# Scan stage of a fused block: half of the product with C on GpSimd in seven of sixteen states, second residual in TensorE's sum, its copy on ScalarE

### What is the reference?

```python
def _L0_attn_ref(x, ...):
    h = rmsnorm(x, w_norm1)
    z = h @ W_in.T
    z = z * jax.nn.sigmoid(h @ W_gate.T)
    # selective scan
    dt = softplus(dt_in @ W_dt.T + b_dt); A_bar = exp(dt[..., None] * A)
    Bx = (dt * z)[..., None] * Bm[:, :, None, :]
    h = associative_scan(h_t = A_bar_t * h_(t-1) + Bx_t)
    y = jnp.einsum('blds,bls->bld', h, Cm) + D_skip * z
    x = residual + y @ W_out.T
    hf = rmsnorm(x, w_ffn_norm)
    ffn = jax.nn.silu(hf @ W_gate_ffn.T) * (hf @ W_up.T) @ W_down.T
    return x + ffn
h = h + _L0_attn_ref(_layernorm(h, axis=-1), ...)
```

### Which lines change?

In seven states of sixteen (POOLED) VectorE scans the second half (492 elements) straight into hc instead of hs, and multiplies the first half only; GpSimd multiplies the second half in hc in place, in its next step, ahead of the next Bx. TensorE waits for that before its second product with the identity in such a state. The second residual is no longer added by VectorE: TensorE starts the down projection's sum with a product of the identity and x1, and ScalarE copies the sum to H.

```diff
+        POOLED = (0, 1, 2, 3, 5, 7, 8)
+        def pooled(i, s):
+            return i * len(POOLED) + sum(k < s for k in POOLED)
+        def rows_c(par, s):
+            return CL[:, s % GROUP, :] if par == 1 and s // GROUP == 3 else BC[:, s // GROUP, 1, s % GROUP, :]
 # sync, before a group of C rows is overwritten
                     sp.wait_ge(s_hc, old + 4)
+                    sp.wait_ge(s_hp, pooled(j - 1, 4))
 # tensor, post
                 if s == 14:
+                    pe.wait_ge(s_add, p + 1)
                     pe.wait_ge(s_av, p * 4 + 4)
                     for h in range(2):
                         if not is_last(p):
                             free(f"N{h}", p, other)
+                        pe.matmul(ps[0:S, wide(f"N{h}", p), 0:2 * D], ident[0:S, 0:S], x1[:, 2 * h:2 * h + 2, :], start=True, stop=False)
                         for q in range(2):
                             c = (2 * h + q) * S
                             for k in range(NF):
                                 mm = pe.matmul(ps[0:S, wide(f"N{h}", p), q * D:(q + 1) * D], av[:, k, c:c + S], wdn[:, k, :],
-                                               start=k == 0, stop=k == NF - 1)
+                                               start=False, stop=q == 1 and k == NF - 1)
 # tensor, add_y
                 for h in range(2):
+                    if h == 1 and s in POOLED:
+                        pe.wait_ge(s_hp, pooled(i, s) + 1)
                     mm = pe.matmul(ps[:, BANK_Y + h, 0:HALF], ident[:], f2(hc[:, s % LONG])[:, h * HALF:(h + 1) * HALF],
 # scalar, post
+                if s == 15:
+                    for h in range(2):
+                        act.wait_ge(s_dn, p * 2 + (h + 1))
+                        act.activation(H[:, bass.ds(p * G + 2 * h, 2), :].rearrange("p j c -> p (j c)"), ps[0:S, wide(f"N{h}", p), 0:2 * D], ACT.Copy).then_inc(s_H, 1)
 # vector, post
-                if s in (14, 15):
-                    h = s - 14
-                    if h == 0:
-                        v.wait_ge(s_add, p + 1)
-                    v.wait_ge(s_dn, p * 2 + (h + 1))
-                    v.tensor_tensor(H[:, bass.ds(p * G + 2 * h, 2), :], x1[:, 2 * h:2 * h + 2, :],
-                                    ps[0:S, wide(f"N{h}", p), 0:2 * D].rearrange("p (j c) -> p j c", j=2), ALU.add).then_inc(s_H, 1)
 # vector, scan
-                    at_least(v, s_hc if h else s_hm, i * STATE + t)
+                    at_least(v, s_hc if h or (t - 1) % STATE in POOLED else s_hm, i * STATE + t)
+                    direct = h == 1 and t % STATE in POOLED
+                    if direct:
+                        at_least(v, s_ys, i * STATE + (t - LONG + 1))
                     c = slice(h * HALF, (h + 1) * HALF)
-                    v.tensor_tensor_scan(hs[:, c], ps[:, BANK_A + h, 0:HALF], f2(Bx[:, t % RING])[:, c],
+                    v.tensor_tensor_scan((f2(hc[:, t % LONG]) if direct else hs)[:, c], ps[:, BANK_A + h, 0:HALF], f2(Bx[:, t % RING])[:, c],
                                          0.0, ALU.mult, ALU.add).then_inc(s_scan, 1)
 # vector, step
+                C, out = rows_c(par, s), f2(hc[:, s % LONG])
+                if s in POOLED:
+                    v.tensor_tensor(out[:, 0:N], hs[:, 0:N], C, ALU.mult).then_inc(s_hm, 1)
+                    v.tensor_tensor(out[:, N:HALF], hs[:, N:HALF], C[:, 0:HALF - N], ALU.mult).then_inc(s_hc, 1)
+                else:
+                    for a, b, done in ((0, 2, s_hm), (2, 3, s_hc)):
 # gpsimd, step
+                if s - 1 in POOLED:
+                    C, out = rows_c(par, s - 1), f2(hc[:, (s - 1) % LONG])
+                    g.wait_ge(s_scan, 2 * (i * STATE + s))
+                    g.tensor_tensor(out[:, HALF:2 * N], out[:, HALF:2 * N], C[:, HALF - N:N], ALU.mult)
+                    g.tensor_tensor(out[:, 2 * N:3 * N], out[:, 2 * N:3 * N], C, ALU.mult).then_inc(s_hp, 1)
                 if s == 10 and not last:
                     g.wait_ge(s_u, i + 2)
                 if not last or s + AHEAD < STATE:
                     inputs(i, par, s + AHEAD)
```

More of the change, by code:

```diff
@@ L822, in mamba @@
         s_w1 = sem("b_w1"); s_c1 = sem("b_c1"); s_sp = sem("b_sp"); s_dt = sem("b_dt"); s_dtz = sem("b_dtz")
-        s_ab = sem("b_ab"); s_bx = sem("b_bx"); s_scan = sem("b_scan"); s_hc = sem("b_hc"); s_hm = sem("b_hm"); s_ys = sem("b_ys"); s_skip = sem("b_skip"); s_y = sem("b_y")
+        s_ab = sem("b_ab"); s_bx = sem("b_bx"); s_scan = sem("b_scan"); s_hc = sem("b_hc"); s_hm = sem("b_hm"); s_hp = sem("b_hp"); s_ys = sem("b_ys"); s_skip = sem("b_skip"); s_y = sem("b_y")
         s_o = sem("b_o"); s_x1 = sem("b_x1"); s_sq = sem("b_sqs"); s_ms = sem("b_mss"); s_rr = sem("b_rr2"); s_hf = sem("b_hf"); s_tr2 = sem("b_tr2")
@@ L929, in _ @@
                     sp.wait_ge(s_hc, old + 8)
+                    sp.wait_ge(s_hp, pooled(j - 1, 8))
                 spread(1)
@@ L938, in _ @@
                     sp.wait_ge(s_hc, old + 12)
+                    sp.wait_ge(s_hp, pooled(j - 1, 12))
                 spread(2, slice(1, 2))
@@ L1087, in ending @@
                 post(last - 1, 0, 14, None)
-                post(last - 1, 0, 15, None)
                 post(last, 1, 1, None)
@@ L1105, in ending @@
                 post(last, 1, 14, None)
-                post(last, 1, 15, None)
                 pe.wait_ge(fr.s_qT, 3)
@@ L1246, in ending @@
             def ending(last):
+                post(last - 1, 0, 15, None)
                 drain(last)
@@ L1262, in ending @@
                 fr.keep_keys(act, 0, 0, 2, fr.place)
+                post(last, 1, 15, None)
             tok.scalar(act, tail)
@@ L1349, in step @@
                 at_least(v, s_ys, i * STATE + (s - LONG + 1))
[L1350 to L1353, removed]
+                C, out = rows_c(par, s), f2(hc[:, s % LONG])
[4 more added lines that the diff above has]
+                    for a, b, done in ((0, 2, s_hm), (2, 3, s_hc)):
+                        v.tensor_tensor(hc[:, s % LONG, a:b], hs.rearrange("p (a n) -> p a n", a=NI)[:, a:b],
+                                        C.rearrange("p (a n) -> p a n", a=1).broadcast_to([128, b - a, N]), ALU.mult).then_inc(done, 1)
                 if not last or s + 1 < STATE:
@@ L1382, in ending @@
             def ending(last):
-                post(last - 1, 0, 14, None)
-                post(last - 1, 0, 15, None)
                 fr.stats(v, own, 0)
@@ L1396, in ending @@
                 post(last, 1, 13, None)
-                post(last, 1, 14, None)
-                post(last, 1, 15, None)
                 v.wait_ge(s_H, 2 * ROUNDS + 2)
```

### What does the profiler show before the change?

One profiled execution on the slowest core, in us unless ns is written; L12 is line 12 of the kernel. 1 busy time (PEld: TensorE's weight loads), 2 busy tenths in 40 slices (PEclk: granted clock), 3 DMA queues, 4 the chain that ended last, 5 costly groups with the idle time before them and its releaser, 6 DMA issues.

```text
span 1357.3 us, 20617 instructions
## 1 busy us (share of the span) xinstructions
PE 1192.2 (88%) x5716; PEld 754.8 (56%) x5717; DVE 1067.9 (79%) x2393; ACT 702.1 (52%) x1628; POOL 739.3 (54%) x465
## 2 busy tenths in 40 slices
PE   6985867568998889898987789999999889999996
PEld 4432434224444445455443468888888666676674
DVE  5999697989999899989999646778887646666663
ACT  1256431776776778676856345555552462233232
POOL 3047662877888686959696410135555565222322
PEclk9997878798999999999999899999997789999998
DMA  6200002651615152423430044001112133222221
GB/s 176 71 1 0 28 9 61 240 190 40 221 33 206 28 202 81 149 87 143 140 123 0 1 143 138 9 17 25 26 26 55 34 59 53 41 39 38 38 39 22
DMA packets 76919, 102.83 MB, mean 76 GB/s; under 512 B 13562, under 2 KB 65369, under 8 KB 76825
## 3 DMA queue, kind: packets, MB, share of 16 engines
q1 hardware_dynamic: 57490, 90.82, 20.4%
q0 software_dynamic: 17152, 9.24, 5.1%
q10 hardware_dynamic: 2184, 1.72, 0.5%
HBM read 70.23 MB, written 30.18 MB: 74 GB/s over the span
## 4 chain that ended last, share of the span: by engine, by line
PE 56%; DVE 19%; ACT 12%; issue 9%; POOL 2%; DMA 1%; DVEq 1%; SPq 0%; ACTq 0%; POOLq 0%
PE ps L1069 6%; PE ps L2298 6%; PE ps L2276 5%; DVE ps L1340 3%; PE ps L1713 3%; ACT ps L1208 3%; PE ps L1050 3%; PE ps L1655 3%; PE ps L2281 3%; PE ps L983 3%; PE ps L1728 3%; PE ps L2288 3%; PE ps L277 2%; PE ps L270 2%; DVE hc L1352 2%
## 5 line engine op out<-in xcount | busy, mean ns | idle before, releaser
L1452 POOL TENSOR_TENSOR Bx<-dtz,BC 128x984 f32<-128x984 f32 x128 | 289.6, 2288 | 77.1 <-DVE ps L1340 46.1
L1069 PE MATMUL ps<-hc,b_id 128*128 128x492 f32 x512 | 249.0, 612 | 61.6 <-DVE hc L1352 47.0
L1340 DVE TENSOR_TENSOR_SCAN ps<-ps,Bx 128x492 f32<-128x492 f32 x256 | 288.4, 1172 | 6.9 <-POOL Bx L1452 5.8
L1208 ACT ACTIVATE ps<-dt,A 128x324 f32<-128x324 f32 (+1 forms) x512 | 213.1, 457 | 51.5 <-DVE ps L1340 50.6
L1069 PEld LDWEIGHTS ps<-hc,b_id 128*128 128x128 f32 x512 | 91.8, 195 | 174.1 <-issue 120.6
L2434 POOL DMA_INDIRECT out<-yt,dest x48 | 74.8, 1558 | 160.6 <-DVE yt L2420 150.7
L2353 ACT ACTIVATE hT__6165<-ps,e_b 128x128 f32<-128x128 f32 x288 | 79.4, 374 | 154.1 <-PE ps L2288 154.0
L1352 DVE TENSOR_TENSOR hc<-ps,BC 128x656 f32<-128x656 f32 x224 | 139.1, 663 | 5.3 <-PE ps L1069 1.5
L2298 PE MATMUL ps<-W,hT__6165 128*128 x576 | 109.5, 327 | 1.1 <-DVE yb L2414 1.1
L2129 POOL DMA_INDIRECT buckets<-XS,c_slot x64 | 90.6, 1416 | 32.0 <-issue 15.8
L2298 PEld LDWEIGHTS ps<-W,hT__6165 128*128 128x128 f32 x576 | 91.7, 191 | 1.7 <-issue 1.7
(11 more groups left out here) (283 smaller groups left out, 2415.9 us busy)
## 6 DMA issues: line engine op xcount, KB each, us to landing
BC<-bc_rows SPq DMA_DIRECT2D x16, 1312.0 KB, 9.2
BC<-bc_rows SPq DMA_DIRECT2D x28, 656.0 KB, 6.9
buckets<-b_zero SPq DMA_DIRECT2D x8, 2288.0 KB, 14.8
xg<-buckets SPq DMA_DIRECT2D x48, 104.0 KB
xc<-in_xcol SPq DMA_DIRECT2D x4, 1176.0 KB, 9.4
W<-in_w1d SPq DMA_DIRECT2D x8, 576.0 KB, 10.2
W<-in_w2d SPq DMA_DIRECT2D x8, 576.0 KB, 10.3
CL<-bc_rows SPq DMA_DIRECT2D x4, 656.0 KB, 8.2
```

The source lines that it names most:

```text
L1069: mm = pe.matmul(ps[:, BANK_Y + h, 0:HALF], ident[:], f2(hc[:, s % LONG])[:, h * HALF:(h + 1) * HALF], start=s == 0, stop=s == STATE - 1)
L1208: a = act.activation(ps[:, BANK_A + h, c:c + w].rearrange("p (g t) -> p g t", t=S)[:, :, 1:S], dt[:, (par + t // STATE) % 2, m, g0 * S:g1 ...
L1340: v.tensor_tensor_scan(hs[:, c], ps[:, BANK_A + h, 0:HALF], f2(Bx[:, t % RING])[:, c], 0.0, ALU.mult, ALU.add).then_inc(s_scan, 1)
L1452: g.tensor_tensor(Bx[:, t % RING], dtz[:, p], BC[:, t % STATE // GROUP, 0, t % GROUP, :].rearrange("p (a n) -> p a n", a=1).broadcast_to([ ...
```

### What were the times without the change?

| | |
|---|---|
| time, median of 3 (lowest to highest) | 1356.89 us (1353.74 to 1357.17) |
| profiled execution: time, span | 1359.36 us, 1357.3 us |
| TensorE matmul busy | 1192.2 us (88%) |
| VectorE busy | 1067.9 us (79%) |
| ScalarE busy | 702.1 us (52%) |
| GpSimd busy | 739.3 us (54%) |
| mean granted TensorE clock | 0.941 |

### What was expected?

VectorE was taken as the limit, with GpSimd taking over after the change. Six middle rounds at 1 us each (6 us) plus 3 and 4.5 us for first and last gave 13.5 us: 1357 to about 1343 us, range 1330 to 1357.

### What happened to the run time?

Run time went up by 0.92%.

| | before | after |
|---|---|---|
| time, median of 10 (lowest to highest) | 1356.62 us (1352.55 to 1360.88) | 1369.12 us (1361.0 to 1372.55) |
| profiled execution: time, span | 1359.36 us, 1357.3 us | 1366.9 us, 1365.1 us |
| VectorE busy | 1067.9 us | 1043.0 us |
| GpSimd busy | 739.3 us | 812.3 us |
| TensorE matmul busy | 1192.2 us | 1197.7 us |

The kernel became slower: the ratio of the times is 1.0092, 95% interval 1.0071 to 1.0114. Over the span VectorE is busy 25 us less and GpSimd 73 us more; the time did not follow the first of them.

The account below looks back on a forecast made before the run.

Parts of the forecast that it names:

- VectorE is the limit where the change acts: In the stretch where the change acts, VectorE, busy 57.90 of 60 us, was taken to set the pace.
- 4.7 us a round off VectorE: VectorE's shorter products in seven states (3.6 us) and two dropped residual sums bring its round from about 62 to 57 us.
- GpSimd pays 1.4 us per state: In seven states a round, GpSimd's products of 164 and 328 elements cost about 1.4 us, 9.9 us per round.
- GpSimd's 63 to 64 us: GpSimd's work per round was to rise from 54 to 63 to 64 us, against a round of about 64 us.
- just under the old pace: GpSimd takes over as the limit in the six middle rounds, leaving a gain of 1 us each, 6 us.
- The way to the other side: TensorE waits for GpSimd in seven states, hc buffers run out, VectorE waits: about 1367 us; slower given 0.12.
- The first and the last round gain 3 and 4.5 us: The first and last rounds, lacking part of the side work, were to gain 3 and 4.5 us.
- The missing side work: Part of the side work is absent in the first and last rounds; the last has no step sizes on GpSimd.
- TensorE's identity products, under 2.4 us a round: Two float32 identity products of 384 columns for the residual add under 2.4 us, bringing TensorE's round to about 61 us.
- a saving of 1.1 us a round on VectorE: Per round, VectorE no longer makes the two residual sums of 536 ns each.

### Why was the prediction wrong?

It forecast 1343 us, 13.5 us faster; the kernel took 1369.1 us, 12.5 us slower.

**The main cause.** The half product put GpSimd's work in front of TensorE's. In states 5, 7 and 8 TensorE, whose work has a fixed order, waits for GpSimd's half product before it comes to the products for the step sizes, so ScalarE's u (the exponential in the step sizes' softplus) and all that stands behind it on ScalarE, the decays of the next states too, come late. In a middle round states 9 to 12, in which nothing was moved to GpSimd, took 18.0 instead of 16.3 us. The half product alone made the kernel 11.9 us slower (1368.9 us). With GpSimd's two residual sums (2 us) moved from state 6 to state 9, where GpSimd waits for u, 6.6 us of that came back with no work removed, and states 9 to 12 took 16.3 us again. With GpSimd's product cut from 492 to 4 columns, which leaves work out, the kernel took 1347.0 us, and seven rounds took 13.1 us less than with the full half product (439.6 against 452.7 us, from the first copy of y to the last sum of y). With the half product in states 0 to 3 only, the kernel took 1356.5 us, as before. From VectorE's last gate product (state 5) to its second feed-forward product (state 11) a round took 23.1 us before, 24.4 with the half product in all seven states, 22.7 with the sums moved and 22.7 with 4 columns.

**"VectorE is the limit where the change acts": the step that failed first.** The prediction took 4.7 us a round off VectorE and expected the round to follow until GpSimd stopped it. The limit was read from an average, 57.9 of 60 us busy. In states 4 to 6 VectorE and TensorE hold each other: VectorE has no idle time there, TensorE's weight loads wait 0.5 to 0.9 us a state for VectorE's z, and the chain of waits of the kernel before is put down to TensorE:

```profile
521.81 1.37 PE ps L983 x4
523.18 0.75 PE ps L986 x4
523.93 1.85 PE ps L1069 x4
525.78 1.11 PE ps L983 x4
526.89 0.75 PE ps L986 x4
527.64 1.85 PE ps L1069 x4
529.49 1.74 PE ps L1007 x6
```

The middle three add up to 1.11 + 0.75 + 1.85 = 3.71 us, the distance from scan to scan in these states. A product that is 0.5 us shorter shows only in part in such a ring. In one middle round the scans of states 3, 5, 7 and 8 were followed by the next state's after 3.44, 3.71, 3.45 and 3.45 us before, and after 3.34, 3.38, 3.21 and 3.21 us with the change: 0.9 us of the 2.0 us that left VectorE there. In states 0 to 2 nothing showed at the end, as VectorE waits there for ScalarE's decays and TensorE's output projection: they took 3.77, 3.53 and 5.22 us before and 3.86, 3.71 and 6.34 us with the change. With the half product alone they took 3.44, 3.12 and 6.23 us; what states 0 and 1 saved was lost in state 2. So with GpSimd's part nearly free (4 of its 492 columns), the 25 us that left VectorE in seven rounds gave 4.6 us in those rounds (439.6 instead of 444.2 us). The Trainium skill, Perfetto Trace Analysis, "Identifying the Most-Contended Engine", says to find the engine with the highest occupancy and to optimize that one first. This case's trace does not bear that out: VectorE had the highest occupancy of the elementwise engines in that stretch (57.9 of 60 us), and even with GpSimd nearly free less than a fifth of the work taken off it came out as time in the rounds.

**"GpSimd pays 1.4 us per state": right in size, wrong in effect.** It measured 0.54 + 0.89 = 1.43 us, seven times 10.0 us a round. The Trainium skill, GPSIMD Engine Reference, "Elementwise — side-by-side cycle accounting", puts a float32 tensor_tensor on GpSimd at about twice VectorE's time; the trace agrees, with 886 against 496 ns for 328 elements, 1.8 times. What failed was the comparison of sums: GpSimd's 63 to 64 us were set against a round of 64, and "just under the old pace" was taken for free. The sum was also rounded down: 51.31 of 60 us is 54.7 us a round, which with 9.9 gives 64.6 us, above the round of 64. But not the total was the limit: 5 us a round were still idle after the change, and moving 2 us of GpSimd's work within the round gave 6.6 us. From its root in state 4 to its wait for u in state 10 GpSimd worked 18.1 us without a pause, its waits there fell from 0.80 + 4.10 to 1.69 us, and TensorE waited up to 1.56 us for a half product. There GpSimd was the limit.

**The way to the other side that was named was right in kind.** The prediction named TensorE waiting in order for GpSimd, at about 1367 us, and gave a slower outcome a chance of 0.12. But it had the lag reach VectorE through used up hc buffers. VectorE's wait for those does not appear in four rounds after the change; the lag went through the step sizes and u instead. That the named time was only 2 us off is therefore in part luck. This should have been the main case: the step sizes stand right behind the waiting sum in the program.

**"The first and the last round gain 3 and 4.5 us".** Up to the first copy of y the kernel after is 2.0 us ahead, which is in the spread between executions (306.7 to 315.8 us over all kernels). The last round gained nothing: 58.7 us from its copy of y to the end of the last sum of y, before and after. Its states 3, 5, 7 and 8 came 1.2 us sooner together, but state 2 took 6.5 instead of 5.3 us and state 11 5.7 instead of 4.25 us. The missing side work did not turn VectorE's saving into time.

**"TensorE's identity products, under 2.4 us a round": the size held and the end was left out.** They took 0.81 us each, 1.6 us a round. The residual's part alone (no half product on GpSimd) made the kernel 4.7 us slower; its profile shows 2.0 us more in the rounds and 2.5 us more behind them, where the last y is copied only after the two copies to H; that this order is what costs the 2.5 us was not tested. The prediction had a saving of 1.1 us a round on VectorE for it.

**What stays open.** The half product and the residual cost 11.9 and 4.7 us alone and 12.5 us together; the intervals of the three runs are wide enough for the parts to add up. In the profiled executions the seven rounds take 8.5 us more with the half product alone, 2.0 with the residual alone and 7.9 us with both. The clock at the head of the loop (below) may play a part, but no run varied it alone. With the sums moved, 5.8 us of the half product's loss were left. Two places show in the profile: state 14, where VectorE now waits 0.78 us for the first Bx of the next round and which takes 5.1 instead of 4.3 us, and state 2, behind the output projection (6.3 instead of 5.2 us). What each costs was not separated.

### What carries over to other kernels?

In a software pipeline with fixed orders on every engine, do not compare sums of work per round: for each piece that moves, look at what stands behind it in the order of the engine that consumes it, and whether the new producer is ahead or behind in that very state. Busy time over a stretch names the candidates only; the chain of waits, state by state, says whose shorter work would show. Work with slack, such as a residual sum, belongs behind work that another engine waits for; here moving 2 us of it gave 6.6 us.

### What did the runs show of the hardware that was not expected?

At every second round the engines go back to the head of the loop, and there ScalarE is idle for 3.0 to 4.1 us ahead of its copy of y, and VectorE ahead of a product for 1.2 to 1.4 us, which the waits view puts down to issue. TensorE, which waits for the copy, idles meanwhile, and in some of these turns its clock is lower afterwards. The stretch of 12 us around such a turn, for the half product alone, the kernel before and the residual alone (windows view, clock third from the end):

```profile
572.00:584.00 12.00, 7.64 (x16) 3.77 (x15) 7.02 (x10) 7.08 (x17) 12.00 (x11) 0.75 0.01 3
```

```profile
567.00:579.00 12.00, 7.71 (x23) 4.07 (x22) 8.38 (x10) 7.48 (x17) 10.30 (x5) 0.86 0.01 3
```

```profile
563.00:575.00 12.00, 9.00 (x37) 5.73 (x36) 7.65 (x10) 7.81 (x18) 10.16 (x5) 1.00 0.01 3
```

The work of TensorE right behind the turn, the first sum of y (4 records) and the output projection, for the same three kernels:

```profile
578.72 3.62 PE L1081 MATMUL ps<-hc,b_id 128*128 128x492 f32 x4 [4.36 <-ACT y L1236]
582.13 5.35 PE L1035 MATMUL ps<-wo,y 128*82 128x192 f32 x24
```

```profile
573.96 3.40 PE L1069 MATMUL ps<-hc,b_id 128*128 128x492 f32 x4 [4.29 <-ACT y L1226]
577.20 4.06 PE L1025 MATMUL ps<-wo,y 128*82 128x192 f32 x24
```

```profile
569.43 1.89 PE L1080 MATMUL ps<-hc,b_id 128*128 128x492 f32 x4 [3.00 <-ACT y L1239]
571.15 4.06 PE L1032 MATMUL ps<-wo,y 128*82 128x192 f32 x24
```

In the first of them the clock right behind the turn was 0.50:

```profile
578.00:582.00 4.00, 3.28 (x4) 1.44 (x5) 2.43 (x3) 4.00 (x10) 4.00 (x4) 0.50 0.01 2
```

In the kernel with the half product alone and in the kernel before, TensorE had been idle for 4.4 and 4.3 us, the granted clock fell to the lower level, 1.2 GHz, and the same work took 3.62 + 5.35 and 3.40 + 4.06 us. With the residual alone it had been idle for 3.0 us, the clock stayed at 2.4 GHz, and the work took 1.89 + 4.06 us. The length of the pause alone does not tell the two apart, as the same turn in the kernel with the whole change shows:

```profile
575.98 3.35 PE L1083 MATMUL ps<-hc,b_id 128*128 128x492 f32 x4 [3.22 <-ACT y L1242]
579.12 4.34 PE L1035 MATMUL ps<-wo,y 128*82 128x192 f32 x24
```

Its other turn, after 3.08 us of idle time, took 1.89 + 4.06 us. Where the clock stayed up, the first sum gave back 3.40 - 1.89 = 1.5 us, about as much as the 1.6 us of identity products that TensorE does in a round for the residual. That these products are what kept the clock up was not tested. The Trainium skill, Runtime: NRT & Kernel Launch, "Instruction fetch mechanics", says that a taken branch to code outside the fetched window stalls the engine until that code arrives. The pause at the head of the loop would fit that; no run here separates it from another cause.
